# Output rows inside the attention's loop, gate parts side by side, and the score carried with the row

**Trace summary.** One profiled execution on the slowest core, in us unless ns is written; L12 is line 12 of the kernel. 1 busy time (PEld: TensorE's weight loads), 2 busy tenths in 40 slices (PEclk: granted clock), 3 DMA queues, 4 the chain that ended last, 5 costly groups with the idle time before them and its releaser, 6 DMA issues.

```text
span 468.6 us, 10308 instructions
## 1 busy us (share of the span) xinstructions
PE 420.7 (90%) x3255; PEld 401.9 (86%) x3256; DVE 308.5 (66%) x560; ACT 243.2 (52%) x443; POOL 232.0 (50%) x328
## 2 busy tenths in 40 slices
PE   4999979999999999899994368999999999999992
PEld 4899968999999999788994357999999999999981
DVE  2777893575557457425666728778887877878860
ACT  4555654455345345315553047667666766766640
POOL 5677825352353335102340335576666667667632
PEclk9999998999999999956997559999999999999997
DMA  7765227000000000009956920111101110111100
GB/s 246 251 217 166 71 85 274 1 1 0 2 0 0 0 0 0 1 5 365 373 155 82 376 62 11 44 36 34 43 31 34 36 45 29 34 42 30 23 1 0
DMA packets 22297, 37.56 MB, mean 80 GB/s; under 512 B 4957, under 2 KB 15731, under 8 KB 22020
## 3 DMA queue, kind: packets, MB, share of 16 engines
q1 hardware_dynamic: 19780, 31.44, 20.9%
q0 software_dynamic: 2496, 5.87, 4.5%
HBM read 32.36 MB, written 5.92 MB: 82 GB/s over the span
## 4 chain that ended last, share of the span: by engine, by line
PE 64%; issue 12%; DVE 10%; POOL 5%; DMA 3%; ACT 3%; SPq 1%; DVEq 1%; POOLq 0%; ACTq 0%
PE bank L914 60%; DMA tab_add<-tok_b 1%; PE bank L1127 1%; POOL sq_lo L401 1%; DVE g_tok L748 1%; PE bank L1040 1%; ACT s_k L507 1%; PE bank L968 1%; DMA out<-o_sb,si 1%; PE bank L1008 1%; DVE q_lo L688 1%; POOL payload L414 1%; ACT qp L557 1%; POOL qs_hi L391 1%; DMA row<-rows_scratch,gi 1%
## 5 line engine op out<-in xcount | busy, mean ns | idle before, releaser
L914 PE MATMUL bank<-xT,w_s 128*128 128x128 f32 x832 | 99.1, 279 | 0.0
L914 PEld LDWEIGHTS bank<-xT,w_s 128*128 128x128 f32 x832 | 97.3, 196 | 0.0
L451 POOL TENSOR_TENSOR act_lo<-act_f,act_hi 128x640 fp32r<-128x640 f32 x26 | 40.3, 1549 | 51.1 <-ACT act_hi L594 36.5
L878 DVE TENSOR_TENSOR act_f<-bank,b_c 128x1024 f32<-128x1024 f32 x26 | 31.8, 1224 | 26.9 <-PE bank L914 26.9
L377 POOL TENSOR_TENSOR x_lo<-x_raw,x_hi 128x384 fp32r<-128x384 f32 x38 | 39.5, 1059 | 16.6 <-ACT x_hi L473 14.6
L914 PE MATMUL bank<-wemb_hi,x_lo 128*128 128x256 f32 x114 | 35.2, 309 | 7.3 <-POOL x_lo L377 7.2
L914 PE MATMUL bank<-w_hi,act_lo 128*128 128x256 f32 x130 | 41.6, 320 | 0.0
L914 PE MATMUL bank<-wff,act_f 128*128 x156 | 38.2, 381 | 1.2 <-DVE o_sb L893 0.7
L591 ACT ACTIVATE act_f<-act_f 128x1024 f32<-128x1024 f32 x26 | 27.6, 1062 | 21.3 <-DVE act_f L878 21.3
L882 DVE TENSOR_TENSOR w_lo<-wff,w_hi 128x1280 fp32r<-128x1280 f32 x26 | 38.5, 1481 | 0.0
L586 ACT COPY w_s<-wff 128x1024 f32 x26 | 27.1, 1041 | 19.6 <-DMA wff<-W 19.6
(11 more groups left out here) (205 smaller groups left out, 1190.3 us busy)
## 6 DMA issues: line engine op xcount, KB each, us to landing
wff<-W SPq DMA_DIRECT2D x16, 1024.0 KB, 11.9
x_raw<-xin SPq DMA_DIRECT2D x19, 448.0 KB, 3.9
rows_scratch<-h_tok SPq DMA_DIRECT2D x4, 512.0 KB, 7.8
w_raw<-w_all SPq DMA_DIRECT2D x1, 1024.0 KB, 6.0
b_bc<-b SPq DMA_DIRECT2D x1, 1024.0 KB, 9.6
w_raw<-w_all SPq DMA_DIRECT2D x2, 384.0 KB, 4.1
row<-rows_scratch,gi POOLq DMA_INDIRECT x26, 2.9
out<-o_sb,si POOLq DMA_INDIRECT x26, 2.5
```

The lines of the kernel that those rows point to most:

```text
L451: nc.gpsimd.tensor_tensor(act_lo[p][:], act_f[p][:, KF - KS:, :], act_hi[p][:].bitcast(F32), ALU.subtract).then_inc(S.act_lo_ready, 1)
L878: V.tensor_tensor(act_f[p][:], bank[p][:].rearrange("p a (b t) -> p (a b) t", t=P), b1_c[:, bass.ds(e, 1), :].rearrange("p a k -> p (a k)" ...
L914: return nc.tensor.matmul(o, lhsT, rhs, start=first, stop=last, skip_group_check=True)
```

**Starting point.**

- time, median of 3: 467.69 us (467.68 to 468.88)
- the profiled execution's own time: 470.36 us
- its span: 468.6 us
- PE (TensorE) busy: 420.7 us, 90%
- DVE (VectorE) busy: 308.5 us, 66%
- ACT (ScalarE) busy: 243.2 us, 52%
- POOL (GpSimd) busy: 232.0 us, 50%
- mean granted clock of TensorE: 0.94 of full speed

**Reference program.**

```python
h = tok(x)                                   # patch embedding, class token, positions
n = layernorm(h)
q, k, v = heads(n @ Wq.T + bq), heads(n @ Wk.T + bk), heads(n @ Wv.T + bv)
q1, k1 = exp(q/4 @ R - |q/4|**2/2), exp(k/4 @ R - |k/4|**2/2)
kv = k1.T @ v                                # per image and head, 16 x 16
h = h + ((q1 @ kv) / (sum(q1) + 1e-8)) @ Wo.T + bo
n = layernorm(h)
xn = n * rsqrt(mean(n*n) + 1e-6) * rms_w
logits = xn @ gate_w.T                       # 8 experts
e, score = argmax(softmax(logits)), max(softmax(logits))
h = h + score * (silu(xn @ W1[e] + b1[e]) @ W2[e] + b2[e])
```

**Change tried.** The output projection of a tile, its residual and its statistics move into the attention's loop, two tiles in each group from the third on; only tiles 16 to 18 come after it. The residual is added by VectorE instead of an identity product, and the output bias is added to the rows ahead of time, so its product goes too. The gate is carried as 8 extra columns of each row: `gate_w * rms_w` is multiplied with the first layernorm's parts in stage 1 and with `Wo` once, so that a row's last 8 columns end as its unnormalized logits, and the mean and deviation of the row are applied for all tiles at once. The gate's high and low part are side by side in one operand of 16 columns. The score is the third number stored with the row's mean and deviation, and the one-hot products carry the token's number alone. Expert loads are spread.

```diff
+DE = D + 8
+RX = 3
 # sync: order of the transfers
+            sp.wait_ge(S.gprep_mm, 1)
+            load_expert(5, S.wff_in)
+            for c in range(IN_LOOP // 4):
+                save_rows(4 * c, 4)
+            sp.wait_ge(S.k_mm, NG)
+            load_expert(2, S.wff_in)
+            sp.wait_ge(S.s_mm, NG)
+            sp.wait_ge(S.fk_mm, NG)
+            load_expert(6, S.wff_in)
+            save_rows(IN_LOOP, LAST - IN_LOOP)
+            save_rows(LAST, NT - LAST)
+            for e in (3, 4):
+                load_expert(e, S.wff_in)
+            sp.wait_ge(S.score_ready, 1)
             sp.dma_start(rows_d[:, D:].rearrange("(i p) d -> p i d", p=P), mr[:]).then_inc(S.mr_saved, 16)
+            load_expert(7, S.wff_in)
 # gpsimd, at the end of split_sums(i, p); scalar has high_out and keep_stats ahead of its exponentials
+                if not isinstance(i, int) or i >= 2:
+                    for n in range(2 if inside(g, NG) else 4):
+                        low_out(2 * (i - 2) + n, 2 * p + n if n < 2 else 2 * (1 - p) + n - 2)
-            for c, val in ((0, id1[:]), (2, t19_2[:])):
-                nc.gpsimd.tensor_tensor(payload[:, :, c, :], st_hot[:], val[:, :, None].broadcast_to([P, NT, NS]),
-                                        ALU.mult).then_inc(S.payload_pool, 1)
 # scalar, after the loop
+            nc.scalar.activation(std2[:], mr[:, :, 1], ACT.Sqrt, bias=eps_n[:, 0:1], scale=1.0 + RMS_EPS).then_inc(S.h2_std, 1)
 # vector, in attend(i, p)
+            def add_rows(t, b):
+                dve.wait_ge(S.wo_mm, t + 1)
...
+                V.tensor_tensor(h, h, bk(b)[:, 0:DE], ALU.add).then_inc(S.h2_kept, 1)
+                if isinstance(g, int) and g < 4:
+                    add_bo(range(5 * g, min(5 * g + 5, NT)))
 # vector, router
+            r("centred", V.tensor_tensor(logit[:], h_tok[:, :, D:], logit[:], ALU.subtract))
...
+            V.reciprocal(mr[:, :, 2], t19[1][:]).then_inc(S.score_ready, 1)
+            V.tensor_tensor(payload[:], st_hot[:], id1[:, :, None].broadcast_to([P, NT, NS]), ALU.mult).then_inc(S.payload_ready, 1)
 # tensor
+            def gate_cols(first, cols):
+                for k in range(KD):
+                    for n, x in enumerate((xn_lo, xn_hi)):
+                        ins = mm(bk(6)[:, 0:cols], g_both[:, k, :], x[:, k, bass.ds(first * P, cols)],
+                                 k == 0 and n == 0, k == KD - 1 and n == 1)
+            def gate_prep():
+                for i in range(NT):
+                    nc.tensor.transpose(bk(6)[:, 2 * i * NE:2 * (i + 1) * NE], xg[0:2 * NE, i * P:(i + 1) * P], ident[0:2 * NE, 0:2 * NE])
...
-            def residual(i, p):
-                    mm(o, ident, h_tok[:, bass.ds(i, 1), :].rearrange("p a d -> p (a d)"), True, False)
-                    mm(o, ones_r[:], bo_split[:], False, False)
+            def residual(t, q, b):
+                pe.wait_ge(S.ol_ready, t + 1)
+                for m in range(KD):
+                    ins = mm3(bk(b)[:, 0:DE], (oh[q][:, m, :], ol[q][:, m, :]), (wo_hi[:, m, :], wo_lo[:, m, :]),
+                              m == 0, m == KD - 1)
 # tensor, in attend(i, p), behind the k features
+                    if not isinstance(i, int) or i >= 2:
+                        pe.wait_ge(S.qp_ready, g + 1)
+                        for n in range(2):
+                            residual(2 * (i - 2) + n, 2 * p + n, n)
-            pipeline(pe, NT, 3, residual, 4, 4, start=2)
-                mm(bk(7)[:, 0:3 * NS], sp_hot[:, i, :], payload[:, i, :, :].rearrange("p c s -> p (c s)"),
+                mm(bk(7)[:, 0:NS], sp_hot[:, i, :], payload[:, i, :],
```

More of the change, by code:

```diff
@@ L125, in vit_kernel @@
         mid = Region(2 * EB, 5 * EB)
+        xn_lo = mid.put("xn_lo", [P, KD, NT * P], F32R)
+        xn_hi_at = mid.at
         xn_hi = mid.put("xn_hi", [P, KD, NT * P], F32R)
-        xn_lo = mid.put("xn_lo", [P, KD, NT * P], F32R)
         vt1 = mid.put("vt1", [P, KD, GI, SL], F32)
@@ L138, in vit_kernel @@
         tab_tmp = late1.put("tab_tmp", [P, D], F32R)
-        sums = Region(5 * EB + (0), 6 * EB)
+        gap = Region(5 * EB, 6 * EB)
+        g_both = gap.put("g_both", [P, KD, P], F32R)
+        xg = gap.put("xg", [P, NT * P], F32)
+        woT = gap.put("woT", [P, KD, D], F32)
+        sums = Region(6 * EB, 7 * EB)
         sq_hi = [sums.put(f"sq_hi{c}", [P, KD, GC], F32R) for c in range(2)]
@@ L143, in vit_kernel @@
         qs_lo = sums.put("qs_lo", [P, KD, GC], F32R)
-        late2 = Region(6 * EB, top0)
-        outT = late2.put("outT", [P, KD, NT * P], F32)
+        outT = at("outT", [P, KD, NT * P], F32, base + xn_hi_at)
+        late2 = Region(7 * EB, top0)
         kv_sb = late2.put("kv_sb", [P, 2, 2, 4 * P], F32)
@@ L182, in vit_kernel @@
         h_start = top.at
-        h_tok = top.put("h_tok", [P, NT, D], F32)
+        h_tok = top.put("h_tok", [P, NT, DE], F32)
         bias_start = top.at
@@ L216, in vit_kernel @@
         s_k = ph2.put("s_k", [P, KD, GC], F32)
[L217 to L223, removed]
+        oh = [(ph2 if p < 2 else late2).put(f"oh{p}", [P, KD, P], F32R) for p in range(4)]
+        ol = [(ph2 if p < 2 else late2).put(f"ol{p}", [P, KD, P], F32R) for p in range(4)]
         R = NE * NT
@@ L229, in vit_kernel @@
         rq = Region(bias_start, work_start)
+        logit = rq.put("logit", [P, NT, NE], F32)
+        std2 = rq.put("std2", [P, NT], F32)
         first_max = rq.put("first_max", [P, NE, NT], F32)
@@ L234, in vit_kernel @@
         tot = rq.put("tot", [P, NE, NT], F32)
[L235 to L239, removed]
+        mx = rq.put("mx", [P, NT], F32)
+        t19 = [t19_0, t19_1, t19_2] + [rq.put(f"t19_{i}", [P, NT], F32) for i in range(3, 6)]
+        slot_i = rq.put("slot_i", [P, NT], I32)
+        st_i = rq.put("st_i", [P, NT], I32)
+        sp_i = rq.put("sp_i", [P, NT], I32)
         t8 = [rq.put(f"t8_{i}", [P, NE], F32) for i in range(6)]
@@ L244, in vit_kernel @@
         st_hot = rr.put("st_hot", [P, NT, NS], F32)
-        sc_hi = rw.put("sc_hi", [P, NT], F32R)
-        payload = rr.put("payload", [P, NT, 3, NS], F32R)
+        payload = rr.put("payload", [P, NT, NS], F32R)
         ffn_a, ffn_b = Region(h_start, bias_start), Region(work_start, arena_bytes)
@@ L251, in vit_kernel @@
         act_lo = [ffn_b.put(f"act_lo{p}", [P, KS, P], F32R) for p in range(2)]
-        xT = [ffn_b.put(f"xT{p}", [P, KD, P], F32) for p in range(2)]
-        row = [ffn_b.put(f"row{p}", [P, D + 2], F32) for p in range(2)]
-        h2c = [ffn_b.put(f"h2c{p}", [P, D], F32) for p in range(2)]
+        xT = [ffn_a.put(f"xT{p}", [P, KD, P], F32) for p in range(2)]
+        row = [ffn_b.put(f"row{p}", [P, D + RX], F32) for p in range(2)]
+        h2c = [ffn_b.put(f"h2c{p}", [P, D + RX], F32) for p in range(2)]
         x_sb = ffn_a.put("x_sb", [P, D], F32)
@@ L381, in _, with low_out @@
             nc.gpsimd.memset(vt[0][:, :, :, N:], 0.0).then_inc(S.tail_zero, 1)
+            pool.wait_ge(S.xg_mm, NT // 4 + 1)
             nc.gpsimd.memset(outT[:, :, T:], 0.0).then_inc(S.tail_zero, 1)
+            def low_out(t, q):
+                settle(pool, S.oh_ready, t + 1, S.cst_in, CST)
+                after(pool, S.wo_mm, t - 3)
+                nc.gpsimd.tensor_tensor(ol[q][:], outT[:, :, bass.ds(t * P, P)], oh[q][:].bitcast(F32),
+                                        ALU.subtract).then_inc(S.ol_ready, 1)
+            pool.wait_ge(S.woT_mm, 1)
+            pool.wait_ge(S.w_split, 5)
             def split_sums(i, p):
@@ L401, in split_sums @@
                         nc.gpsimd.tensor_tensor(sq_lo[c][:], sq[:], sq_hi[c][:].bitcast(F32), ALU.subtract).then_inc(S.sums_ready, 1)
[L402 to L412, removed]
-            for c, val in ((0, id1[:]), (2, t19_2[:])):
-                nc.gpsimd.tensor_tensor(payload[:, :, c, :], st_hot[:], val[:, :, None].broadcast_to([P, NT, NS]),
-                                        ALU.mult).then_inc(S.payload_pool, 1)
+                if not isinstance(i, int) or i >= 2:
+                    for n in range(2 if inside(g, NG) else 4):
+                        low_out(2 * (i - 2) + n, 2 * p + n if n < 2 else 2 * (1 - p) + n - 2)
+            pipeline(pool, NG, 1, split_sums, 4)
+            for t in range(LAST, NT):
+                low_out(t, t % 4)
             pool.wait_ge(S.h2_saved, 16 * 5)
@@ L494, in body, with xg_out @@
                         nc.scalar.mul(r_hi[:], rbd_raw[:], 0.25).then_inc(S.w_hi, 1)
-            pipeline(act, NT, 3, body, 4, 4)
+                if p % 4 == 0 and (not isinstance(i, int) or i >= 8):
+                    xg_out(i - 8, 4 * P)
+            def xg_out(first, cols):
+                act.wait_ge(S.xg_mm, (first + 4) // 4)
+                nc.scalar.copy(xg[0:2 * NE, bass.ds(first * P, cols)], bk(6)[0:2 * NE, 0:cols]).then_inc(S.xg_out, 1)
+            pipeline(act, NT, 3, body, 8, 4)
+            xg_out(16, (NT - 16) * P)
+            act.wait_ge(S.woT_mm, 1)
```

(144 more changed lines are left out.)

208 lines of the change are left out of this document (98 added, 110 removed).

**Estimate beforehand.** TensorE was taken to bound the attention loop, so work moved there costs its full time. Net -17 us up to the router and -3 us in it: 467.7 - 17 - 3 = 447.7, rounded to 448 us, range 440 to 456.

**Outcome.** Faster: a run takes 3.7% less time than it did.

The changed kernel takes 451.38 us, median of 4 runs (450.42 to 453.26), against 468.28 us for the kernel before beside it. The ratio is 0.963, with a 95% interval from 0.957 to 0.969: about 17 us less.

What follows compares the result with a forecast made beforehand.

Steps and rivals of the forecast that it cites:

- A stage of 42.9 us becomes about 8 us: Between last attention output and router's first reduction: the row stage shrinks to three tiles, about 8 us, taking away 35 us.
- What is moved into the loop costs TensorE's full time, 0.7 us a tile: Attention loop: TensorE is the bound, so six matmuls per tile add 0.7 us, 8 us for twelve tiles.
- GpSimd's additional splits stall TensorE by 0.6 us in six groups: Attention loop: GpSimd splits two more tiles per group ahead of the q' split TensorE awaits, adding 4 us.
- The gate's preparation costs 8 us: Added work: 20 wide products and about 30 transposes and small ones for the gate, put at 8 us.
- The last group gives 2 us: Last attention group: its wait for the reciprocals is traded against four tiles, -2 us.
- The router gives 3 us: Router: cheaper payload, products with a third of the columns and the score's operations gone, together -3 us.
- the payload's: Router: GpSimd's 3.48 us payload goes and VectorE builds one of about 0.7 us instead.
- The products: Router: the 4.26 us of one-hot products have a third of the columns, counted among its savings.
- the transfers: Router: late row scores and last expert, queued behind two experts, land about when the gather is ready; 3 us in range only.
- The expert stage is unchanged: Expert tiles after the router: no change in time expected.

**Why the prediction was right in sum and where its steps missed.**

The change made the kernel 17 us faster (451.4 against 468.3 us, ratio 0.957 to 0.969); 448 us with a range of 440 to 456 had been predicted. The sum came out partly by luck, as several terms were off in opposite directions. The main cause is that a stage of its own, in which 19 tiles were projected, normalized and multiplied with the gate, went away: from the last attention output to the router's first reduction there were 42.9 us before and are 10.1 after. With sixteen of these tiles, and the writes of their rows, put back behind the loop the kernel was 11 us slower (462.5 us).

- **A stage of 42.9 us becomes about 8 us.** Nearly right: 10.1 us, 2.1 us more. Two things make it up, which the run with all rows behind the loop tells apart. In the new form (six products a tile, no identity, bias, transpose or gate product) but behind the loop, the stage takes 28.2 us and the kernel 462.5 us. So the new form took 14.8 us from the stage, and the place another 18.1 us.
- **What is moved into the loop costs TensorE's full time, 0.7 us a tile.** Right: the six middle groups grew by 8.5 us for twelve tiles, 0.71 us each (from 16.4 to 17.8 us a group), and with the rows behind the loop five of the six were 16.3 to 16.5 us again; the first was 19.0 us, with TensorE's clock at half in part of it. The place pays although TensorE is full in the loop, because in a stage of its own a tile costs what its slowest engine takes, here 1.13 us with VectorE adding rows and taking statistics for 20.4 of 28.2 us, while in the six groups of the loop VectorE had room (busy 58.6 of 98.4 us before). The placing is worth 462.5 - 451.4 = 11 us in all. Some of this may be clock: with the rows behind the loop TensorE ran the first 8 us of the stage at 0.52; how much, no run isolates.
- **GpSimd's additional splits stall TensorE by 0.6 us in six groups.** Wrong: the whole growth is the products' own time, nothing is left for a stall, and TensorE's only wait for these splits inside the loop is 0.5 us in the last group.
- **The gate's preparation costs 8 us.** Right in size, as far as it can be told: up to the first attention output the changed kernel takes 7.2 us more, with whatever else changed ahead of it, and the four variants made of it take 5.8 to 8.1 us more.
- **The last group gives 2 us.** Right in direction, too small: 4.8 us (18.17 to 13.37 us), with four tiles more in it. The term left out the clock. Before, VectorE took the reciprocals first, TensorE was busy only 5.4 of the group's first 7.5 us, and its clock stood at 0.50 from 198 to 218 us. Now the masks of `kv` come first and the clock stays at 1.0 through the group. With the reciprocals put first again the changed kernel took 461.9 us (ratio 0.982 to the kernel before, against 0.963) and the group 21.7 us in its profile; the kernel before with masks first took 464.8 us instead of 468.9, its group 11.8 us. The order is thus a large part of the gain: about 9 us by undoing it (5 to 11 us in single executions), but 4 us alone. So the parts don't add up; that the clock is lost or kept by all of them together is a reading of these traces and was not isolated. The Trainium skill, page "TensorE: Matmul & The Clock Gate", section "What's actually happening", says that the throttled state is the default and activity releases it, with two levels only. The trace agrees: 0.50 and 1.00 are the levels, values between them are means over a stretch, and the fall follows on TensorE's wait for the masks (1.7 us before, 2.8 us with the order undone).
- **The router gives 3 us.** Wrong, and the one step of wrong sign: from its first reduction to the first expert row it takes 3.5 us more (20.6 to 24.1). Up to the issue of the first gather it is 0.6 us shorter (17.5 to 16.9 us), and the gather, which brings the rows of an expert tile, then takes 7.10 us instead of 3.04. Of the forecast's savings, the payload's is only half there: VectorE builds it in 0.67 us where GpSimd took 3.48, but the first part of the other one-hot list (about 1.3 us), which VectorE built meanwhile before, now stands behind it, so TensorE starts 1.5 us earlier and not 2.8. The products did not shrink with their columns, see the rows below. And the transfers, to which the forecast gave nothing in the middle and 3 us in the range, set the end. The mean, deviation and score of all rows can be written only after the softmax, in 2432 pieces of 12 B, behind experts 3 and 4 in the same queue. This write did land about when the gather's list was ready, as forecast (0.8 us after it). But while its pieces pass, the DMA engines move under 100 GB/s for 5.4 us, expert 7 is used only from 253.4 us on, and the gather waits among these transfers. With the same numbers written as 128 large pieces the last expert comes 3.9 us earlier after the first reduction, and the stretch is 21.9 us. What remains over 20 is the gather among the other transfers, 5.7 us: this is read from the two traces and was not isolated by a run of its own. In the kernel's time neither this nor the same write from ScalarE's queue made a difference beyond the scatter (449.5 and 450.3 against 451.4 us).
- **The expert stage is unchanged.** 1.6 us shorter in the profiled pair; no run looks at why.

These are the products that turn the one-hot lists into tables, first with 78, then with 26 columns (TensorE's groups of that stretch, kernel before and after):

```profile
L914 PE MATMUL bank<-payload,sp_hot 128*128 128x78 f32 x19 | 4.2, 413 | 9.0 <-POOL payload L414 9.0
```

```profile
L990 PE MATMUL bank<-payload,sp_hot 128*128 128x26 f32 x19 | 4.2, 368 | 7.5 <-DVE sp_hot L924 7.5
```

Both take 4.2 us for 19, or 0.22 us each, at 1.2 GHz: the moving columns, 78 or 26, don't set the pace. What stayed the same is the load of 128 weights with each product, and that this load sets it is inferred; no run changed it. The Trainium skill, "TensorE: Matmul & The Clock Gate", section "LDWEIGHTS (loading the stationary operand)", says that a load's time goes with the stationary operand's columns, which stayed 128 here; this fits. By its formula 128 columns would be 107 ns (an estimate), half of the 0.22 us measured for each product, and here the measurement decides.

The errors had opposite signs, and that they cancel is luck. In the profiled pair the loop was 3.5 us cheaper than said, the last group 2.8, the expert stage 1.6 and the gate's preparation 0.8 us, the shrunken stage 2.2 us and the router 6.5 us dearer; they cancel, and the pair differs by 20.0 us as the sum did. By the medians it is 17 us, and the measured time is 3.4 us above the forecast one.

**What to carry to other kernels.**

Work moved from a stage of its own into a loop that one engine fills is paid there at that engine's own rate, and wins if the stage paid the rate of another engine, or a chain: compare the two per tile (here 0.71 and 1.13 us) before moving it. Before a small operation is put ahead of what TensorE waits for, look at the granted clock behind the wait: cutting a wait of 1.7 us to 0.5 made the last group of the kernel before 6.4 us shorter. A shortened stage brings its transfers together; list the bytes and the small pieces that must pass between its new bounds, since they may set its end.

**What the runs showed of the hardware.**

- A write of 2432 pieces of 12 B in SyncE's queue, between large transfers, kept the DMA engines busy (shares of 0.82 to 0.98) for some 5.4 us at 66 to 90 GB/s. From ScalarE's queue beside SyncE's large transfers the same pieces took 15.4 us to land, but the large ones kept 338 to 407 GB/s and the last expert came 19.7 instead of 23.7 us after the first reduction. The Trainium skill, "DMA: Bandwidth & Descriptors", section "Issuing engines are not separate DMA queues", says that transfers of several issuing engines interleave on the same 16 DMA engines and that issuing from several only saves the sequencer's time. The interleaving is seen here; for small pieces beside large ones the other queue saved 4 us of the large ones' arrival (one profiled execution of each), so that in this case the measurement decides against the second half. The kernel's time did not show it.
- The same gather of 128 rows landed in 3.0 us where the DMA engines moved 50 GB/s over it (with the write from ScalarE's queue) or 184 GB/s (the kernel before), and in 7.1 us where they moved 382 GB/s (the changed kernel).
- Half clock outlasts its cause: in the kernel before TensorE waits 1.7 us for the masks, then runs at 1.2 GHz from 198 to 218 us although it is busy 10.6 of the 11.5 us up to 209.5; with the masks ahead of the reciprocals the wait was 0.5 us, the clock stayed full and the same group was 6.4 us shorter (18.2 to 11.8 us).
